# First scores of the next graph between the parts of its V, a split last product, and (1+eps) on the diagonal

**Trace summary.** How to read it: one execution, slowest core, us unless ns; L and a number is a source line. 1 busy time by engine, 2 the same in 40 slices (tenths; PEclk the granted TensorE clock), 3 DMA queues, 4 the chain that set the end, 5 groups by cost and what they waited for, 6 DMA issues and landing times.

```text
span 4830.8 us, 108587 instructions
## 1 busy us (share of the span) xinstructions
PE 4717.3 (98%) x43520; PEld 3873.3 (80%) x43520; DVE 3231.4 (67%) x6546; ACT 2712.5 (56%) x5634; POOL 2456.9 (51%) x2362
## 2 busy tenths in 40 slices
PE   7999999999999999999999999999999999999998
PEld 5888888788887888878888778887787877878777
DVE  6749577495774947659486584865849568495673
ACT  5729357293662836638275382754828448284571
POOL 6528274372743728447183472835628255282651
PEclk9999999999999999999999999999999999999999
DMA  5132041320413204132130321303113031220410
GB/s 161 53 92 85 10 140 45 96 80 12 143 41 101 76 23 136 36 105 80 34 120 32 110 75 44 115 28 116 69 49 111 27 121 65 67 97 23 125 52 9
DMA packets 202277, 362.78 MB, mean 75 GB/s; under 512 B 26672, under 2 KB 127792, under 8 KB 201776
## 3 DMA queue, kind: packets, MB, share of 16 engines
q1 hardware_dynamic: 201776, 355.84, 23.1%
HBM read 104.08 MB, written 16.78 MB: 25 GB/s over the span
## 4 chain that ended last, share of the span: by engine, by line
PE 89%; POOL 5%; DVE 2%; ACT 2%; issue 1%; SPq 1%; DMA 0%; POOLq 0%; DVEq 0%
PE psum L1121 19%; PE psum L1098 11%; PE psum L1078 9%; PE psum L1016 9%; PE psum L1018 9%; PE psum L1017 9%; PE psum L1261 5%; PE psum L1036 4%; PE psum L1167 4%; PE psum L1044 2%; PE psum L1183 2%; PE psum L1024 1%; POOL rstd L467 1%; PE psum L1200 1%; PE psum L1238 1%; PE psum L1106 1%
## 5 line engine op out<-in xcount | busy, mean ns | idle before, releaser
L820 DVE CUSTOM_DVE_ANT_0 row<-psum,row,we_neg 128x1024 f32<-128x1024 f32 x1024 | 1304.4, 1275 | 35.9 <-DMA row<-adj_sided 18.9
L629 ACT ACTIVATE row<-row,neg_max 128x1024 f32<-128x1024 f32 x1024 | 1173.3, 1146 | 76.4 <-DVE neg_max L820 74.8
L1121 PE MATMUL psum<-ident,row 128*128 128x128 f32 x8192 | 1101.2, 278 | 20.0 <-ACT row L629 19.8
L1121 PEld LDWEIGHTS psum<-ident,row 128*128 128x128 f32 x8192 | 923.7, 142 | 206.5 <-issue 113.3
L537 POOL COPY row<-adj_sided 128x1024 f32 x768 | 784.0, 1044 | 187.6 <-PE psum L1121 180.8
L830 DVE COPY pT<-psum 128x512 f32<-128x512 f32 x1024 | 703.8, 687 | 103.4 <-PE psum L1121 103.2
L1078 PE MATMUL psum<-ks,qs 96*128 96x512 f32 x2048 | 732.8, 440 | 33.2 <-DVE neg_max L820 25.0
L464 POOL TENSOR_SCALAR var_e<-mv 128x4 f32<-128x4 f32 x192 | 38.8, 202 | 1334.9 <-DVE mv L857 1328.3
L639 ACT ACTIVATE pT<-psum 128x512 f32<-128x512 f32 x1024 | 599.0, 585 | 99.8 <-PE psum L1121 99.2
L1016 PE MATMUL psum<-z_lo,adjT_hi 128*128 128x256 f32 x2048 | 601.3, 294 | 0.0
L1017 PE MATMUL psum<-z_hi,adjT_hi 128*128 128x256 f32 x2048 | 579.3, 283 | 0.0
(11 more groups left out here) (128 smaller groups left out, 7637.6 us busy)
## 6 DMA issues: line engine op xcount, KB each, us to landing
row<-adj_sided SPq DMA_DIRECT2D x256, 512.0 KB, 3.0
adj_n<-in_adj_dram SPq DMA_DIRECT2D x64, 1024.0 KB, 7.2
x<-in_x_dram SPq DMA_DIRECT2D x32, 1024.0 KB, 6.0
ks<-k_hi SPq DMA_DIRECT2D x256, 128.0 KB, 2.5
qs<-q_hi SPq DMA_DIRECT2D x512, 64.0 KB, 2.5
ks<-k_lo SPq DMA_DIRECT2D x128, 128.0 KB, 2.5
qs<-q_lo SPq DMA_DIRECT2D x256, 64.0 KB, 2.0
out_dram<-y_out SPq DMA_DIRECT2D x32, 512.0 KB, 3.2
```

Source lines behind the costliest of these rows:

```text
L629: nc.scalar.activation(row[:, u % ROW_SLOTS, :], row[:, u % ROW_SLOTS, :], ACT.Exp, scale=-1.0, bias=neg_max[:, u:u + 1], accum_out=row_su ...
L820: nc.vector.tensor_tensor_reduce(row[:, n % ROW_SLOTS, :], score_pair(n), row[:, n % ROW_SLOTS, :], we_neg[:, n % H:n % H + 1], 3e38, ALU. ...
L1121: last = nc.tensor.transpose(pT_bank(k)[:, i * P:(i + 1) * P], row[:, u % ROW_SLOTS, j * P:(j + 1) * P], ident)
```

**Starting point.**

| | before |
|---|---|
| median of three runs | 4829.88 us (4829.81 to 4831.78) |
| the profiled execution's own time | 4832.8 us |
| its span in the trace | 4830.8 us |
| TensorE busy (PE) | 4717.3 us, 98% |
| VectorE busy (DVE) | 3231.4 us, 67% |
| ScalarE busy (ACT) | 2712.5 us, 56% |
| GpSimd busy (POOL) | 2456.9 us, 51% |
| chain that ended last, TensorE's share | 89% |
| granted TensorE clock | 0.994 |

**Computes.**

```python
# layer 0: attention with 8 heads of 32, edge weights as bias, only along edges
scores = q @ k.T / sqrt(32) + adj * W_e[h];  scores = where(adj, scores, -inf)
x = ln(x + (softmax(scores) @ v) @ W_o.T)
# layer 1: xn = ln(x)*gamma + beta;  L = I - D_out^-1/2 adj D_in^-1/2
x = ln(x + softplus(xn @ W_self + (L @ xn) @ W_neigh))
# layer 2: h = ln(x)*gamma + beta
x = ln(x + x + relu((adj @ h) @ W_rel + b_rel + h @ W_root))
# layer 3
h = (1 + eps) * x + adj @ x
x = ln(x + relu(h @ W1 + b1) @ W2 + b2)
```

**Patch.** The first four units' scores alternate with the four parts of the V projection, which moves from the end of a graph to the start of the next one's attention. GpSimd copies the first three rows of a graph (unit 2 was a DMA's). The second half of the output's normalisation goes from VectorE to ScalarE, into the next graph's attention. `uT` and `w2` are split into high and low parts, and the last product becomes three f32r products for one. The diagonal blocks of the transposed adjacency get (1+eps) added (sum on GpSimd, high part on ScalarE, low part on VectorE), and the products with `diag_eps` go. In the first graph the later adjacency loads are issued after the first rows' DMA. Loads and the split of `w2`, semaphores and some unchanged waits are left out here.

```diff
+    EARLY_ROWS = 3
...
-        uT = at("uT", m + 48 * KB, [P, KT, N], F32)
+        uT_hi = at("uT_hi", m + 48 * KB, [P, KT, N], F32R)
+        u_raw = at("u_raw", m + 32 * KB, [P, KT, N], F32)
+        uT_lo = at("uT_lo", m + 32 * KB, [P, KT, N], F32R)
...
+        def diagonal(t, half):
+            w = t.ap[0][0]
+            return bass.AP(t.tensor, t.offset + half * (NT * HALF + TPH * HALF), [[w, P], [HALF + P, TPH], [1, P]])
...
+                        elif b > 0:
+                            sp.wait_ge(y3_ps.sem, y3_ps.at(b - 1, NP))
                         sp.dma_start(row[:, n % ROW_SLOTS, :], adj_sided[t % 2][:, bass.ds(shift[i], N)])\
                             .then_inc(row_in[i].sem, 16)
+                        if n == DMA_HEADS[1] and b > 0:
+                            store(b - 1, 1)
...
+            def norm_shift3(b):
+                ts = slice(TPH, 2 * TPH)
+                pool.wait_ge(rstd_done[3][0].sem, rstd_done[3][0].at(b, 2))
+                nc.gpsimd.tensor_tensor(mean_root[:, 0, ts], mv[:, ts, 0], rstd[:, 0, ts], ALU.mult)\
+                    .then_inc(y_shift.sem, 1)
+                pool.wait_ge(y_shift.sem, y_shift.at(b, 1))
+                nc.gpsimd.tensor_scalar(neg_mean[:, 0, ts], mean_root[:, 0, ts], -1.0, 0.0, ALU.mult, ALU.add)\
+                    .then_inc(y_shift.sem, 1)
+            def copy_row(b, n):
+                t, h = n // H, n % H
+                if n >= ROW_SLOTS:
+                    pool.wait_ge(pT_ps.sem, pT_ps.at(b, 2 * (n - ROW_SLOTS) + 2))
+                elif b > 0 and n < 2:
+                    pool.wait_ge(u_ps.sem, u_ps.at(b - 1, KT * NH))
+                elif b > 0:
+                    pool.wait_ge(y3_ps.sem, y3_ps.at(b - 1, NP))
+                nc.gpsimd.tensor_copy(row[:, n % ROW_SLOTS, :], adj_sided[t % 2][:, bass.ds(shift[h], N)])\
+                    .then_inc(bias_done.sem, 1)
...
+                for half in range(NH):
+                    if half == 0:
+                        pool.wait_ge(adjT_lo_done.sem, adjT_lo_done.at(b, NT * NH))
+                    nc.gpsimd.tensor_tensor(diag_full[:, half, :, :], diagonal(adjT_hi[v].bitcast(F32), half),
+                                            diagonal(adjT_lo.bitcast(F32), half), ALU.add).then_inc(diag_sum.sem, 1)
+                    pool.wait_ge(diag_sum.sem, diag_sum.at(b, half + 1))
+                    nc.gpsimd.tensor_tensor(diag_full[:, half, :, :], diag_full[:, half, :, :],
+                                            diag_eps[:, :].unsqueeze(1).to_broadcast([P, TPH, P]), ALU.add)\
+                        .then_inc(diag_eps_sum.sem, 1)
...
-                for half in range(NH):
-                    norm_root(b, 3, half, 0)
+                norm_root(b, 3, 0, 0)
+                if has_next:
+                    pool.wait_ge(sided.sem, sided.at(b + 1, 3))
+                    for n in range(EARLY_ROWS):
+                        copy_row(b + 1, n)
+                norm_root(b, 3, 1, 0)
+                norm_shift3(b)
...
+            def normalise_y(b):
+                act.wait_ge(y_shift.sem, y_shift.at(b, 2))
+                act.wait_ge(summed[3].sem, summed[3].at(b, NP))
+                if b > 0:
+                    act.wait_ge(out_stored.sem, out_stored.at(b, 0))
+                for t in range(TPH, NT):
+                    nc.scalar.activation(y_out[1][:, t - TPH, :], res[:, t, :], ACT.Identity, scale=rstd[:, 0, t:t + 1],
+                                         bias=neg_mean[:, 0, t:t + 1]).then_inc(y_done.sem, 1)
...
+                    if n == 0:
+                        if b == 0:
+                            act.wait_ge(k_stacked.sem, k_stacked.at(0, NH * STACK))
+                        project_v(b, 0)
...
+                    if n == LAG:
+                        project_v(b, 2)
+                        if b > 0:
+                            normalise_y(b - 1)
+                    if n == LAG + 1 and b > 0:
+                        act.wait_ge(y_done.sem, y_done.at(b - 1, NT))
...
                 act.wait_ge(conv_ps.sem, conv_ps.at(b, NP))
+                for half in range(NH):
+                    act.wait_ge(diag_eps_sum.sem, diag_eps_sum.at(b, half + 1))
+                    nc.scalar.activation(diagonal(adjT_hi[v], half), diag_full[:, half, :, :], ACT.Copy)\
+                        .then_inc(diag_hi.sem, 1)
...
-                for k in range(0, KT * NH, 2):
+                for k in range(KT * NH):
                     act.wait_ge(u_ps.sem, u_ps.at(b, k + 1))
-                    nc.scalar.activation(uT[:, k % KT, (k // KT) * HALF:(k // KT + 1) * HALF], bank[4 + k % 4][:, :],
-                                         ACT.Relu, bias=b1[:, k % KT:k % KT + 1]).then_inc(u_act.sem, 1)
-                if has_next:
-                    project_v(b + 1)
+                    cols = slice((k // KT) * HALF, (k // KT + 1) * HALF)
+                    nc.scalar.activation(uT_hi[:, k % KT, cols], bank[4 + k % 4][:, :], ACT.Relu,
+                                         bias=b1[:, k % KT:k % KT + 1]).then_inc(u_hi.sem, 1)
+                    if k % 2 == 0:
+                        nc.scalar.activation(u_raw[:, k % KT, cols], bank[4 + k % 4][:, :], ACT.Relu,
+                                             bias=b1[:, k % KT:k % KT + 1]).then_inc(u_act.sem, 1)
+                if not has_next:
+                    normalise_y(b)
...
+                    if n < NP - 1 or NP <= n < UNITS:
+                        add_max(n)
+                    if n == NP - 2:
+                        add_max(NP - 1)
+                    if n == 0 and b > 0:
+                        row_moments(b - 1, 3, 1)
+                    if n in (1, LAG + 1):
+                        project_v(b, 1 if n == 1 else 3)
+                    if n == LAG + 1 and b > 0:
+                        dve.wait_ge(y_done.sem, y_done.at(b - 1, NT))
...
+                for half in range(NH):
+                    dve.wait_ge(diag_hi.sem, diag_hi.at(b, half + 1))
+                    nc.vector.tensor_tensor(diagonal(adjT_lo, half), diag_full[:, half, :, :],
+                                            diagonal(adjT_hi[v].bitcast(F32), half), ALU.subtract)\
+                        .then_inc(diag_lo.sem, 1)
                 if has_next:
                     project(b + 1, 0, q_hi[1 - v], q_lo[1 - v])
...
+                def u_low(k):
+                    dve.wait_ge((u_act, u_dve)[k % 2].sem, (u_act, u_dve)[k % 2].at(b, k // 2 + 1))
+                    dve.wait_ge(u_hi.sem, u_hi.at(b, k + 1))
+                    cols = slice((k // KT) * HALF, (k // KT + 1) * HALF)
+                    nc.vector.tensor_tensor(uT_lo[:, k % KT, cols], u_raw[:, k % KT, cols],
+                                            uT_hi[:, k % KT, cols].bitcast(F32), ALU.subtract).then_inc(u_lo.sem, 1)
+                for k in range(0, KT * NH, 2):
+                    u_low(k)
+                    dve.wait_ge(u_hi.sem, u_hi.at(b, k + 2))
+                    nc.vector.tensor_scalar(u_raw[:, (k + 1) % KT, (k // KT) * HALF:(k // KT + 1) * HALF],
+                                            bank[4 + (k + 1) % 4], b1[:, (k + 1) % KT:(k + 1) % KT + 1], 0.0, ALU.add,
+                                            ALU.max).then_inc(u_dve.sem, 1)
+                    u_low(k + 1)
...
-                    if i % 2:
-                        row_moments(3, i // 2)
-                        normalise(3, i // 2, 0, y_out[i // 2], y_done)
-                if has_next:
-                    project_v(b + 1)
+                    if i == 1:
+                        row_moments(b, 3, 0)
+                        normalise(3, 0, 0, y_out[0], y_done)
+                if not has_next:
+                    row_moments(b, 3, 1)
...
+                def unit_scores(n):
+                    t, h = n // H, n % H
+                    if n == 1:
+                        pe.wait_ge(summed[3].sem, summed[3].at(b, 0))
+                    if n >= 2:
+                        pe.wait_ge(logits.sem, logits.at(b, n - 1))
+                    pair = t // 2
+                    if n % (2 * H) == 0:
+                        pe.wait_ge(q_stacked[pair % 2].sem, q_stacked[pair % 2].at(b, STACK * (pair // 2 + 1)))
+                    for half in range(NH):
+                        last = nc.tensor.matmul(score_bank(n, half),
+                                                qs[v][0:TERMS * HD, pair % 2, h, t % 2 * P:(t % 2 + 1) * P],
+                                                ks[0:TERMS * HD, half, h, :], start=True, stop=True)
+                    last.then_inc(scores.sem, 1)
+                for n in range(NP):
+                    unit_scores(n)
+                    project_v(b, n)
+                for n in range(LAG, TURNS):
+                    if NP <= n < UNITS:
+                        unit_scores(n)
...
+                pe.wait_ge(diag_lo.sem, diag_lo.at(b, NH))
                 for k in range(CT * NH):
                     half, c = k // CT, k % CT
```

(150 more changed lines are left out.)

23 lines of the change are left out of this document (10 added, 13 removed).

**Forecast.** The prediction took TensorE to bound the kernel. It summed 88 us removed and 36 us moved, less 7 us (first graph and end) and 26 us (z_lo wait), to 91 us saved: 4738 us, range 4705 to 4775.

**Outcome.** The edit saved 1.4% of the run time.

The changed kernel took 4764.59 us (median of four runs, 4761.49 to 4766.09) against 4830.81 us before: a ratio of 0.9862, with a 95% interval of 0.9845 to 0.9879. It is 66 us faster, where 93 were forecast. The profiled execution took 4766.09 us, its span 4764.3 us, at a granted clock of 0.995.

A forecast was written before the change was run, and what follows sets the result against it.

The forecast's parts named there:

- The diagonal products: Layer 3: sixteen products in four blocks, each holding TensorE 0.81 us, go; 3.2 us saved per graph.
- The last product: TensorE's 13.8 us become 96 f32r products 0.12 us apart, 11.5 us; 2.3 us saved per graph.
- The start of the next graph: Attention: scores between V parts let VectorE work on first rows earlier; 2.4 us back fifteen times, 36 us.
- the added work: Doubled u copies and the first rows on GpSimd were said to fit in idle time.
- The wait for z_lo: Layer 3: the diagonal's low part ahead of q_lo delays z_lo; TensorE waits 1.7 us, 26 us over fifteen graphs.
- The first graph: V used to fill a wait for the stacked queries and now follows it: about 6 us lost.
- The end of the kernel: After the change, 1 us lost at the end.

**Why the forecast had the direction and missed over a quarter of the gain.**

The main cause of the measured 66 us is work taken from TensorE's list in layer 3: the diagonal products saved 3.55 us a graph, the split last product 2.40 us, together 95 us over 16 graphs; TensorE's busy time fell by 92.7 us. The main cause of the gap to the forecast is that GpSimd's early row copies hold up VectorE's output normalisation, which stands before the sums that TensorE waits for. With these copies held back until the normalisation was done, and nothing else changed, the kernel took 4729.80 us, 34.8 us less.

- **The diagonal products.** Forecast 3.2 us a graph from the 0.81 us that a block of them held TensorE; measured 3.55. Each block also delayed the product behind it by about 0.08 us (0.31 us instead of 0.23 to the next start). Right.
- **The last product.** Forecast 2.3 us a graph, from three f32r products 0.12 us apart in place of each f32 one of 0.43 (32 products in 13.8 us; the trace has two records for each); measured 2.40 (13.81 to 11.41 us). Right.
- **The start of the next graph.** This is the step that failed: 36 us were to be gained by giving VectorE its first rows while TensorE projects V, and the added work was said to fit in idle time. From the end of the last product to the output projection a graph went from 139.95 us to 140.86, so fifteen graphs lost 14 us. GpSimd's time was idle, but VectorE paid for its use. The four normalisations took 3.52 us beside the copies instead of 1.38; the sums behind them came late; TensorE stood 1.99 us before the second unit's scores, 24.5 us in all, and the first row's addition began 5.0 us after the last product. Two different changes of order removed the wait: the sums put ahead of the normalisation (4731.83 us) and the copies put behind it (4729.80 us). In both the first row's addition began about 2.9 us after the last product. With six copies instead of three the normalisation took 4.24 us, the wait grew to 37.2 us and the time to 4778.82 us. With the copies put behind the normalisation, the same stretch of the graph read in detail took 138.5 us, 1.4 us less than before the change, where 2.4 less had been forecast; so the size was also too large, for a reason that no run shows. A small part is another wait: four of the fifteen graphs wait 3.9 us in all for the DMA that stacks the low part of q, a wait that the forecast saw for the first graph alone. With V put back ahead of the scores it is absent.
- **The sign was there to be read.** In the kernel before, the second half of the same normalisation already took 2.79 us beside GpSimd's copies and the first half 1.38 us without them. The forecast had no term for this.
- **The wait for z_lo.** The diagonal's low part, put ahead of VectorE's work on q_lo, was to make TensorE wait for z_lo, the low part of layer 3's input, which comes behind both. Forecast 1.7 us a graph, 26 us; measured 1.0 us, 15 us. The mechanism was right: with q_lo put ahead of the diagonal's low part the wait vanished and the kernel took 4748.24 us, 16.4 us less. Only the size was off: VectorE was to start q_lo 4.4 us later, and measured against the time at which TensorE is ready it started 3.4 us later. ScalarE's two diagonal copies took 1.14 us together and VectorE's two 1.29.
- **The first graph.** Forecast a loss of 6 us; it reached its output projection 3.2 us earlier (188.03 to 184.87). V no longer fills the wait for the stacked queries, but before, VectorE also waited 11.0 us there for the third unit's row, which a DMA brought; GpSimd copies it now. With V put back ahead of the scores and the rest kept, it got there at 178.49, so the interleaved order did lose about 6.4 us there, and the forecast left out what the rest of the change gained. The end of the kernel lost about 2 us (8.3 to 10.1 us after the last product), where 1 had been forecast.

The sum of these: -95 + 15 + 14 - 3 + 2 = -67 us, against 66 measured. That the time still fell within 4705 to 4775 us is partly luck. The attention came out 50 us worse than forecast (36 to be gained, 14 lost), which by itself would have given about 4788 us, outside that range. Smaller errors the other way made up for half of it: 7 us in layer 3, 11 at z_lo, 8 in the first graph and the end.

What stays open: the 95 us are read from TensorE's timeline, and no run put the diagonal products or the plain last product back alone. Nor do the runs show, apart from the first graph, what the interleaved order alone is worth. With TensorE's order put back and the rest kept, the kernel took 4794.17 us, but 21.9 us of new waits for VectorE's V copies stand in that. It isn't settled either whether GpSimd's later rows cost anything: VectorE waited 28.6 us for them after the change, and 30.3 us in the run with the sums first, which was 33 us faster.

**What to carry to other kernels.**

Before work is put into another engine's idle time, look whether that engine slows the one on the path: compare the same instruction's time where the two overlap and where they don't (the minimum, median and maximum of one group show it at once). Put what TensorE waits for ahead of what only a store waits for, in the queue of the engine that does both. And when work is added ahead of a chain of small operations, follow the chain to the engine that it feeds: here two instructions ahead of q_lo made TensorE wait for z_lo, which stands behind q_lo.

**What the runs showed of the hardware.**

Two kinds of VectorE's instructions, with all operands in SBUF, took longer beside some of GpSimd's. `y_out` (one SBUF tensor in, f32) took 409 ns at the median before the change and 1108 after it, where 45 of 64 ran beside a copy of GpSimd, near the 1046 ns of one copy. `uT_lo` (two SBUF tensors in) took 2.68 and 2.12 us beside GpSimd's two instructions of 2.40 and 2.73 us, which also read two tensors. Within GpSimd's 3.66 us instruction, which reads one, it took 0.69 us, and 1.56 us where it began together with it. The sums, with one operand in PSUM and one in SBUF, kept their 0.67 us beside copies.

GpSimd lost less, but not nothing: three copies took 3.13 us beside the normalisation and 3.00 without it. Its instruction of 2.73 us took 2.35 in the kernel before, where no `uT_lo` ran beside it, and eight short additions ahead of those took 6.96 us in place of 5.62.

The Trainium skill, on the page "SBUF — State Buffer", section "Who interferes with whom", says that VectorE and GpSimd share one pair of SBUF ports. It says that an instruction of VectorE in a two-port mode takes that pair, and that the engine that comes second blocks for the whole instruction of the other. One with two SBUF inputs contends with a GpSimd instruction that reads SBUF, and one with at most one SBUF input outside those modes isn't touched. The traces agree for the sums (0.67 us unchanged) and for `uT_lo` beside the 2.40 and 2.73 us instructions. They don't agree for `uT_lo` within the 3.66 us instruction, which reads SBUF too and left it at 0.69 us; there the measurement decides. For `y_out` the rule would need a two-port mode, and no run here shows in which mode it ran.
